# Softplus of a selective-scan step with tokens on partitions

## The diff under test

With tokens on partitions, dt's projection becomes a 65th column of B's product, which moves to steps 62 and 63. ScalarE takes the column as its per-partition bias, and a copy of `dt_bias` on every partition as its input, for Relu and Abs (four pieces of 128x384 each, in place of three of 128x512 from PSUM). The terms are laid back with channels on partitions as they are summed: three transposes and one product with the negative identity for each 128x128 block.

```diff
@@ ScalarE, prepare
-                if s in (65, 66):
-                    after(act, dtr_mm, b, 1)
+                if s == 65:
+                    after(act, b_mm, b, 1)
+                    after(act, diagonal, b - 1, 0)
+                    product = psP[:, 0:TC * (NS + 1)].rearrange("p (c n) -> p c n", c=TC)
+                    act.activation(bT[par][:], product[:, :, 0:NS], ACT.Copy).then_inc(bT_ready.sem, 1)
+                    act.activation(dt_raw[:], product[:, :, NS:NS + 1], ACT.Copy).then_inc(dt_raw_ready.sem, 1)
+                if s in (65, 66, 67):
+                    after(act, dt_raw_ready, b, 1)
                     after(act, xc_ready, b, 1)
-                    for m in ((0, 1), (2,))[s - 65]:
-                        act.activation(relu_x[:, m, :], psP[:], ACT.Relu, bias=dt_bias_sb[:, m:m + 1]).then_inc(sp_lin.sem, 1)
-                        act.activation(work_a[:, m, :], psP[:], ACT.Abs, bias=dt_bias_sb[:, m:m + 1]).then_inc(sp_lin.sem, 1)
-                elif s == 67:
-                    after(act, sp_lin, b, 2 * M3)
+                    for c in ((0,), (1, 2), (3,))[s - 65]:
+                        cols = slice(c * DI, (c + 1) * DI)
+                        act.activation(flat(relu_x)[:, cols], dt_bias_all[:], ACT.Relu, bias=dt_raw[:, c, :]).then_inc(sp_lin.sem, 1)
+                        act.activation(flat(work_a)[:, cols], dt_bias_all[:], ACT.Abs, bias=dt_raw[:, c, :]).then_inc(sp_lin.sem, 1)
+                if s == 67:
+                    after(act, sp_lin, b, 2 * TC)
                     act.activation(work_b[:], work_a[:], ACT.Exp, scale=-1.0).then_inc(sp_exp.sem, 1)
...
-                elif s == 71:
-                    after(act, b_mm, b, 1)
-                    after(act, diagonal, b - 1, 0)
-                    act.activation(bT[par][:], psP[:, 0:TC * NS].rearrange("p (c n) -> p c n", c=TC),
-                                   ACT.Copy).then_inc(bT_ready.sem, 1)
@@ TensorE, prepare
-                    for m in ((0, 1), (2,))[s - 62]:
-                        mm = pe.matmul(psP[:], xproj_qr[:, m, :], xc[:, m, :], start=(m == 0), stop=(m == M3 - 1))
+                    for c in (2 * (s - 62), 2 * (s - 62) + 1):
+                        for m in range(M3):
+                            mm = pe.matmul(psP[:, c * (NS + 1):(c + 1) * (NS + 1)], xc[:, m, c * P:(c + 1) * P], xproj_b[:, m, :],
+                                           start=(m == 0), stop=(m == M3 - 1))
                     if s == 63:
-                        mm.then_inc(dtr_mm.sem, 1)
+                        mm.then_inc(b_mm.sem, 1)
                 elif s in (66, 67):
                     if s == 66:
-                        after(pe, sp_lin, b, 2 * M3)
+                        after(pe, bT_ready, b, 1)
+                        after(pe, dt_raw_ready, b, 1)
...
-                elif s == 69:
-                    after(pe, c_copied, b, 1)
-                    for c in range(TC):
-                        for m in range(M3):
-                            mm = pe.matmul(psP[:, c * NS:(c + 1) * NS], xc[:, m, c * P:(c + 1) * P], xproj_b[:, m, :],
-                                           start=(m == 0), stop=(m == M3 - 1))
-                    mm.then_inc(b_mm.sem, 1)
                 elif 72 <= s < 72 + 3 * M3 and (s - 72) % 3 < 2:
                     m, part = divmod(s - 72, 3)
                     if part == 0:
-                        after(pe, bT_ready, b, 1)
+                        after(pe, c_copied, b, 1)
...
-                        pe.matmul(psP[:], ident[:], work_b[:, m, :], start=True, stop=False)
-                        pe.matmul(psP[:], ident_neg[:], rounded[:, m, :], start=False, stop=False)
-                    else:
-                        pe.matmul(psP[:], ident[:], work_a[:, m, :], start=False, stop=False)
-                        pe.matmul(psP[:], ident[:], relu_x[:, m, :], start=False, stop=True).then_inc(dt_mm.sem, 1)
+                    for c in range(TC):
+                        block, cols = psP[:, c * P:(c + 1) * P], slice(c * DI + m * P, c * DI + (m + 1) * P)
+                        if part == 0:
+                            pe.matmul(block, flat(rounded)[:, cols], ident_neg[:], start=(c == 0), stop=False, skip_group_check=True)
+                            pe.matmul(block, flat(work_b)[:, cols], ident[:], is_transpose=True, start=False, stop=False, skip_group_check=True)
+                        else:
+                            pe.matmul(block, flat(work_a)[:, cols], ident[:], is_transpose=True, start=False, stop=False, skip_group_check=True)
+                            mm = pe.matmul(block, flat(relu_x)[:, cols], ident[:], is_transpose=True, start=False, stop=(c == TC - 1),
+                                           skip_group_check=True)
+                    if part == 1:
+                        mm.then_inc(dt_mm.sem, 1)
```

More of the change, by code:

```diff
@@ L181, in tower @@
         conv_bh = sb("conv_bh", [P, M3])
-        xproj_b = sb("xproj_b", [P, M3, NS])
+        xproj_b = sb("xproj_b", [P, M3, NS + 1])
         xproj_c = sb("xproj_c", [P, M3, NS])
         xproj_q = sb("xproj_q", [P, M3, 1])
-        xproj_qr = sb("xproj_qr", [P, M3, P])
+        dt_bias_all = sb("dt_bias_all", [P, DI])
+        dt_raw = sb("dt_raw", [P, TC, 1])
         a_log_sb = sb("a_log_sb", [P, M3, NS])
@@ L362, in tower @@
         z_gate = sig("z_gate", TC)
-        dtr_mm = sig("dtr_mm", 1)
-        sp_lin = sig("sp_lin", 2 * M3)
+        dt_raw_ready = sig("dt_raw_ready", 1)
+        bias_mm = sig("bias_mm", 0)
+        bias_ready = sig("bias_ready", 0)
+        sp_lin = sig("sp_lin", 2 * TC)
         sp_exp = sig("sp_exp", 1)
@@ L459, in tower @@
         POOL_SETS = 15
-        DVE_SETS = DECAYS + 15
+        DVE_SETS = DECAYS + 17
         DVE_SETS3 = 8
@@ L581, in _ @@
             xproj_v = xproj_w.rearrange("(m p) k -> p m k", p=P)
-            load(xproj_b[:], xproj_v[:, :, 0:NS])
+            load(xproj_b[:, :, 0:NS], xproj_v[:, :, 0:NS])
             load(xproj_c[:], xproj_v[:, :, NS:2 * NS])
@@ L945, in _ @@
             act.wait_ge(dve_set.sem, DVE_SETS)
+            act.wait_ge(bias_ready.sem, 1)
             def copy_half(norm, b, call, k, dst, bank):
@@ L1219, in _ @@
             dve.memset(ones[:], 1.0).then_inc(dve_set.sem, 1)
+            dve.memset(relu_x[:, 0, 0:P], 1.0).then_inc(dve_set.sem, 1)
             dve.memset(prob_all[:], 1.0).then_inc(dve_set.sem, 1)
@@ L1225, in _ @@
             dve.wait_ge(pool_set.sem, POOL_SETS)
+            dve.tensor_copy(xproj_b[:, :, NS:NS + 1], xproj_q[:]).then_inc(dve_set.sem, 1)
             dve.tensor_scalar(ident_neg[:], ident[:], -1.0, None, ALU.mult).then_inc(dve_set.sem, 1)
@@ L1230, in _ @@
                 dve.tensor_scalar(diag_d[:, m, :], ident[:], d_skip_sb[:, m:m + 1], None, ALU.mult).then_inc(dve_set.sem, 1)
-                dve.tensor_copy(xproj_qr[:, m, :], xproj_q[:, m, :].to_broadcast([P, P])).then_inc(dve_set.sem, 1)
+                dve.tensor_scalar(rounded[:, m, 0:P], ident[:], dt_bias_sb[:, m:m + 1], None, ALU.mult).then_inc(dve_set.sem, 1)
             dve.wait_ge(act_set.sem, 1)
@@ L1234, in _ @@
             dve.wait_ge(dve_set.sem, DVE_SETS)
+            dve.wait_ge(bias_mm.sem, 1)
+            dve.tensor_copy(dt_bias_all[:], psP[:, 0:DI]).then_inc(bias_ready.sem, 1)
             def layer_norm(norm, b, l, dst, src=h):
@@ L1693, in _ @@
             pe.wait_ge(dve_set.sem, DVE_SETS)
+            for m in range(M3):
+                mm = pe.matmul(psP[:, m * P:(m + 1) * P], relu_x[:, 0, 0:P], rounded[:, m, 0:P], start=True, stop=True)
+            mm.then_inc(bias_mm.sem, 1)
+            pe.wait_ge(bias_ready.sem, 1)
             def transpose_half(norm, src, k, bank):
```

## The program it belongs to

```python
p = xc @ xproj_w                                   # 384 -> 64 + 64 + 1
Bm, Cm = p[..., :64], p[..., 64:128]
dt = softplus(p[..., -1:] + dt_bias)               # one number per token, a bias per channel
A = -exp(A_log)
def step(h, ins):                                  # over the tokens
    xt, Bt, Ct, dtt = ins
    h = exp(A * dtt[..., None]) * h + dtt[..., None] * Bt[:, None, :] * xt[..., None]
    return h, einsum('bn,bdn->bd', Ct, h)
y = (scan(step)(xc, Bm, Cm, dt) + D * xc) * silu(z)
return y @ out_w
```

## Baseline

| | us |
|---|---|
| median of 3 runs | 6877.6 (6873.45 to 6885.64) |
| profiled execution | 6873.27 |
| its span | 6871.5 |
| PE, DVE, ACT, POOL busy in the span | 6059.8, 5211.5, 4878.3, 4395.5 |
| the same from 2174 to 2226 us (52 us around one batch's softplus) | 50.55, 39.63, 51.94, 44.30 |
| the same from 2261 to 2400 us (139 us) | 122.78, 125.14, 122.96, 129.53 |

### Profiler output for the unedited kernel

How to read it: one execution, slowest core, us unless ns; L and a number is a source line. 1 busy time by engine, 2 the same in 40 slices (tenths; PEclk the granted TensorE clock), 3 DMA queues, 4 the chain that set the end, 5 groups by cost and what they waited for, 6 DMA issues and landing times.

```text
span 6871.5 us, 118918 instructions
## 1 busy us (share of the span) xinstructions
PE 6059.8 (88%) x39824; PEld 4553.6 (66%) x39825; DVE 5211.5 (76%) x5427; ACT 4878.3 (71%) x9202; POOL 4395.5 (64%) x2632
## 2 busy tenths in 40 slices
PE   6989889999899898999998999759778888888888
PEld 4788788887887887878878878636424333433344
DVE  4898898988988988889889889712366666666664
ACT  5989899899898898998989989613224444444444
POOL 4999999999999999899999999712101111111112
PEclk9999999999999999999999999879869999999999
DMA  1111111111111111111112111141122121212120
GB/s 51 67 73 65 68 67 66 71 68 68 69 65 68 69 69 70 67 65 70 71 63 71 70 67 67 48 102 36 41 44 49 36 50 36 49 36 50 36 49 8
DMA packets 174164, 405.72 MB, mean 59 GB/s; under 512 B 18256, under 2 KB 133072, under 8 KB 140768
## 3 DMA queue, kind: packets, MB, share of 16 engines
q1 hardware_dynamic: 163744, 377.64, 18.5%
q0 software_dynamic: 9792, 20.10, 1.0%
HBM read 348.46 MB, written 49.22 MB: 58 GB/s over the span
## 4 chain that ended last, share of the span: by engine, by line
POOL 40%; PE 27%; issue 19%; DVE 8%; ACT 4%; SPq 1%; DMA 1%; POOLq 0%; DVEq 0%; ACTq 0%
POOL state L829 35%; DVE neg_max L1547 3%; PE psW L2099 3%; PE psW L1920 3%; POOL b_diag L833 2%; PE psW L2114 2%; PE psW L2103 2%; ACT pT L1180 2%; PE psB L2125 2%; DVE state L1283 2%; PE psY L1930 1%; PE psB L2054 1%; POOL x_sorted L842 1%; PE psC L2125 1%; PE psYT L1730 1%
## 5 line engine op out<-in xcount | busy, mean ns | idle before, releaser
L829 POOL TENSOR_TENSOR state<-state,c_ring 128x1024 f32<-128x1024 f32 x1536 | 3664.2, 2408 | 305.9 <-DVE state L1283 299.2
L1283 DVE TENSOR_TENSOR_SCAN state<-decay,psD 128x1024 f32<-128x1024 f32 x1536 | 3421.0, 2272 | 386.7 <-PE psD L1721 305.0
L970 ACT ACTIVATE decay<-dt,a_neg 128x511 f32<-128x511 f32 x3072 | 2039.9, 714 | 343.1 <-DVE state L1283 336.7
L1720 PE MATMUL psD<-ident,dT 128*128 128x128 f32 x9216 | 1570.8, 280 | 285.6 <-DVE state L1283 273.5
L981 ACT ACTIVATE dT<-uT,bT 128x384 f32<-128x384 f32 x3072 | 1708.8, 606 | 3.0 <-PE psD L1721 3.0
L1730 PE MATMUL psYT<-ident,state 128*128 128x128 f32 x12288 | 1625.7, 276 | 53.7 <-POOL state L829 43.1
L1730 PEld LDWEIGHTS psYT<-ident,state 128*128 128x128 f32 x12288 | 1411.7, 143 | 85.1 <-POOL state L829 84.8
L1720 PEld LDWEIGHTS psD<-ident,dT 128*128 128x128 f32 x9216 | 1114.6, 144 | 515.1 <-DVE state L1283 365.9
L1721 PE MATMUL psD<-b_diag,uT 128*128 128x128 f32 x6144 | 1211.7, 280 | 0.0
L1721 PEld LDWEIGHTS psD<-b_diag,uT 128*128 128x128 f32 x6144 | 951.9, 196 | 0.0
L785 POOL TENSOR_TENSOR rstd<-vare,neg_half 128x4 f32<-128x4 f32 x32 | 32.4, 1012 | 1001.0 <-DVE vare L1269 1001.0
(11 more groups left out here) (312 smaller groups left out, 7032.6 us busy)
## 6 DMA issues: line engine op xcount, KB each, us to landing
c_ring<-c_dram SPq DMA_DIRECT2D x256, 1024.0 KB, 4.7
parts_dram<-parts SPq DMA_DIRECT2D x32, 576.0 KB, 4.0
qs<-parts_dram SPq DMA_DIRECT2D x96, 192.0 KB, 6.3
ks<-parts_dram SPq DMA_DIRECT2D x96, 192.0 KB, 6.4
xt_in<-x_sorted SPq DMA_DIRECT2D x72, 96.5 KB, 1.9
h_in<-h_dram SPq DMA_DIRECT2D x17, 384.0 KB, 3.5
y_in<-y_tok SPq DMA_DIRECT2D x17, 384.0 KB, 4.1
w_sb<-w SPq DMA_DIRECT2D x4, 1536.0 KB, 19.8
```

Source lines behind the costliest of these rows:

```text
L829: pool.tensor_tensor(state[v % STATES][:], state[v % STATES][:], by, ALU.mult).then_inc(weighed.sem, 1)
L970: last = act.activation(decay[v % DECAYS][:, j, 1:T], dt[par][:, m, 1:T], ACT.Exp, scale=a_neg[:, m, n:n + 1])
L1283: dve.tensor_tensor_scan(flat(state[v % STATES]), flat(decay[v % DECAYS]), flat(psD[v % 2]), 0.0, ALU.mult, ALU.add).then_inc(scanned.sem, 1)
L1720: pe.transpose(psD[v % 2][:, j, c * P:(c + 1) * P], dT[n % DRIVES][:, c, m * P:(m + 1) * P], ident[:])
```

## Forecast, written ahead of the run

TensorE was taken to end last usually around the softplus, ScalarE close behind. Of 6.3 us less TensorE work per batch, most of 3.5 us should land; 3 us net over 15 batches, 45 us, gave 6832 us, range 6785 to 6868.

## Measured

About level: a run takes 0.46% less time than it did.

| | before | after |
|---|---|---|
| median, us | 6876.43 (6869.55 to 6885.64, 5 runs) | 6845.71 (6833.10 to 6849.34, 5 runs) |
| ratio, 95% interval | | 0.9954 (0.9943 to 0.9965) |
| span of the profiled execution, us | 6871.5 | 6831.3 |
| PE, DVE, ACT, POOL busy in the span, us | 6059.8, 5211.5, 4878.3, 4395.5 | 5965.2, 5233.8, 4888.7, 4384.8 |

The change saves 31 us, 0.46%; the interval allows 24 to 39. That is 2 us for each of the 15 batches prepared beside a running recurrence. The profiled execution after is the fastest of the five. TensorE is busy 94.6 us less.

What follows compares the result with a forecast made beforehand.

Steps and rivals of the forecast that it cites:

- TensorE's saving: Softplus stretch of each batch: wide passes removed, narrow ones and the 65-column product added, 6.3 us less TensorE work per batch.
- the summing: Steps 72 to 80, where TensorE sums the softplus terms: 3.5 us per batch fall away and most should land.
- Dt's row, B's product and the C product's wait: Removed 2.6 us, 2.8 us (step 69) and some 0.9 us; TensorE's gain at steps 65 to 71 mostly hidden by ScalarE.
- ScalarE's extra work: Eight activations (4.8 us) for six (4.1 us), a small copy and a wait on its own results: about 1 us per batch.
- strongest counter-case: ScalarE already sets the pace throughout the stretch: no TensorE gain, 1.2 us more per batch, 6895 us; slower given 0.10.

## Review

### Why the prediction was right, and where a term was off

Forecast were 6832 us with a range of 6785 to 6868; measured were 6845.7. The direction and the mechanism held; the net per batch was put at 3 us and is about 2. Below, the first part of a batch's stretch runs from the scan behind the second z gate to the scan that waits for ScalarE's decay behind Ln, the second part from there to the finished dt.

- **TensorE's saving.** 6.3 us per batch were counted. Within the recurrence its busy time fell from 3928.8 to 3836.7 us, 6.1 per batch. In the two runs that only shrank or removed VectorE's rounding it fell by 5.3 and 5.1. So the count was near, a little high.
- **Where it would land.** Only the summing was to count, since ScalarE's block hides the rest. With the summing alone put back to 512-column passes the kernel took 6885.8 us, 40 us more. This is the main cause of the gain: in the second part TensorE had filled 29.28 of 29.80 us, and the narrower passes cut it to 27.06 us. The 3.5 us counted for it (its own figures, 10.3 less 6.6, give 3.7) were too much by about 1: with the wide passes that part takes 29.53 us, so the narrow ones are worth 2.47 of the 2.74 us. ScalarE, busy 27.05 of 27.05 us there, looks like the limit that is left; no run shortened its work inside this part, so that is not shown.
- **Dt's row, B's product and the C product's wait.** Their savings were called mostly hidden up to the Ln. They are hidden entirely: the first part ends on ScalarE's decay behind Ln before and after, and it grew by as much as ScalarE's work ahead of that decay.
- **ScalarE's extra work** is the other mis-sized term. It was put at 1 us, but from the 3.5 us of the summing to the 3 counted net only 0.5 went off for everything. It measures 1.23 us (Relu and Abs 0.77, two copies now ahead of Ln 0.46), and the first part pays all of it: 29.82 to 31.04 us. Here the forecast's strongest counter-case, ScalarE setting the pace and 1.2 us more per batch, held for one part of the stretch.
- **The sum as it is.** 2.74 - 1.22 = 1.52 us per batch, 23 us; the first batch's shorter preparation adds some 5 (the recurrence begins at 109.9 against 114.5 us in the two profiles). The other 3 of the 31 lie within the interval of 24 to 39, and no cause is claimed for them. So the steps that the forecast named gave half of its 45 us; the other 8 us of the gain were no part of its working, and that they brought the number nearer was luck.
- **ScalarE as the new limit** was tested: without the two table loads around Ln the changed kernel took 6802.5 us, 43 us less, and its first part fell by 2.77 us. With the same edit the first part of the kernel before fell by only 1.30 us, and the scan there then waited for TensorE; its whole time was even 10 us longer, lost in the attention stage, which the edit doesn't touch, for a reason that stays open. A saving on TensorE made ScalarE's work dear.
- **Not foreseen: the rounding on VectorE** went from 0.94 to 2.93 us per batch. It cost nothing: with the instruction removed the kernel took 6848.4 us, and the wait for ScalarE's decay grew from 81 to 125 us.

### What to carry to other kernels

Before crediting a saving on the engine that ends last, look for the next engine whose rows show no gap through the same stretch: what the change adds to that queue can be paid in full, as the 1.22 us here were. What is taken from it counts only as far as the engine behind it allows: without its table loads ScalarE gave back 1.30 us before the change and 2.77 after. Cut the stretch at the wait that each engine ends and sum each part by itself; here one part lost 1.22 us while the other won 2.74. An instruction that suddenly takes three times as long need not matter, if the next wait absorbs it; removing it shows whether it does.

### What the runs showed of the hardware

VectorE's rounding and GpSimd's multiplication by C did not run together: whichever began first made the other wait. Before, the rounding began 0.16 to 0.24 us ahead in each of the 15 batches and took 0.94 us, and the multiplication, 2.37 us in the median, took 2.93 to 3.01. After, the rounding had to wait some 0.2 us for ScalarE's Exp, GpSimd began 0.11 to 0.13 us ahead in 14 batches, and the rounding took 3.06 to 3.07 us. In the batch of the rounding shown at 2170.02, GpSimd's timeline after:

```profile
2169.90 2.37 POOL L832 TENSOR_TENSOR state<-state,c_ring 128x1024 f32<-128x1024 f32 x1 [0.53 <-DVE state L1293]
```

In the first of the 15 both began at 286.03 us, too close to tell which was ahead; VectorE took 0.96 us and GpSimd 3.19:

```profile
286.03 3.19 POOL L832 TENSOR_TENSOR state<-state,c_ring 128x1024 f32<-128x1024 f32 x1 [0.57 <-DVE state L1293]
```

With the rounding replaced by an operation on one column with two inputs, that operation still lasted 2.26 to 2.28 us in the 14 batches in which the multiplication began first, and 0.16 us in the one in which both began together. The Trainium skill, "SBUF — State Buffer", section "Who interferes with whom", says that the two engines share a pair of ports under an exclusive lock, taken by whoever issues first for the whole instruction, and that a `tensor_scalar` in a two-port mode can contend for it, as does an instruction with two inputs in SBUF beside a GpSimd instruction that reads SBUF. The trace agrees in 29 of the 30 batches before and after, and the other is the one with equal starts.

A pair of table loads cost ScalarE more than its 2 x 1.28 us: 5.23 - 2.39 = 2.84 us from start to start, 1.42 each, since an activation next to a load no longer overlaps its neighbour. The Trainium skill, "ScalarE: Activation LUTs", section "What ACT_TABLE_LOAD costs", gives about 1283 ns for the load, which the rows confirm, and 2.66 us for a switch with its drain; within this full queue the measurement is 1.42 us, and the measurement decides here.
